# A macaron block on one core: the last three pairs of jobs, not two, by seven block products

**Trace summary.** One profiled execution on the slowest core, in us unless ns is written; L12 is line 12 of the kernel. 1 busy time (PEld: TensorE's weight loads), 2 busy tenths in 40 slices (PEclk: granted clock), 3 DMA queues, 4 the chain that ended last, 5 costly groups with the idle time before them and its releaser, 6 DMA issues.

```text
span 529.9 us, 8357 instructions
## 1 busy us (share of the span) xinstructions
PE 517.8 (98%) x3166; PEld 313.3 (59%) x3166; DVE 396.6 (75%) x700; ACT 261.6 (49%) x460; POOL 183.0 (35%) x191
## 2 busy tenths in 40 slices
PE   8999998999999999999999999999989899999997
PEld 7444465556566565655656656566555455566686
DVE  8987685746988979698896969879665668565552
ACT  3896653546244353525436353452753965544510
POOL 1877396535243141524314143342501550000000
PEclk9999999999999999999999999999999999999999
DMA  7802010201102010110201101030261054000012
GB/s 264 333 1 41 0 26 17 40 1 22 20 1 40 2 37 4 21 22 1 41 1 21 19 6 36 1 79 1 63 117 41 1 84 97 0 8 35 0 41 81
DMA packets 45041, 22.06 MB, mean 42 GB/s; under 512 B 38828, under 2 KB 41672, under 8 KB 45000
## 3 DMA queue, kind: packets, MB, share of 16 engines
q1 hardware_dynamic: 45000, 21.52, 15.8%
HBM read 7.88 MB, written 4.19 MB: 23 GB/s over the span
## 4 chain that ended last, share of the span: by engine, by line
PE 80%; DVE 9%; ACT 4%; issue 3%; POOL 2%; DMA 1%; SPq 0%; DVEq 0%; ACTq 0%; POOLq 0%
PE Dn L692 24%; PE G L675 13%; PE U L675 13%; PE T L675 11%; PE U L716 5%; PE G L716 5%; PE T L716 4%; DVE a L1226 2%; ACT xn L819 1%; DVE xhl L1123 1%; PE Dn L709 1%; PE T L692 1%; PE G L692 1%; ACT sil L1004 1%; DVE wn L1284 1%
## 5 line engine op out<-in xcount | busy, mean ns | idle before, releaser
L692 PE MATMUL Dn<-wdn,act 128*128 128x256 f16 x1272 | 156.2, 273 | 1.1 <-DVE wdn L1100 0.6
L952 ACT ACTIVATE act<-a 128x512 f16<-128x512 f32 x116 | 73.2, 631 | 163.0 <-DVE a L1226 152.2
L692 PEld LDWEIGHTS Dn<-wdn,act 128*128 128x128 f16 x1272 | 124.2, 98 | 38.7 <-issue 1.4
L675 PE MATMUL G<-xT,wug 128*128 128x512 f16 x402 | 98.1, 379 | 2.8 <-DMA xT<-xhl 1.8
L1231 DVE SCALAR_TENSOR_TENSOR act<-act,a 128x512 f16<-128x512 f16 x116 | 100.5, 867 | 0.1
L675 PE MATMUL U<-xT,wug 128*128 128x512 f16 x402 | 97.7, 379 | 0.0
L1226 DVE SCALAR_TENSOR_TENSOR a<-U,beta,sil 128x512 f32<-128x512 f32 x67 | 49.9, 745 | 48.8 <-ACT sil L1004 27.7
L675 PE MATMUL T<-xT,wug 128*128 128x512 f16 x348 | 79.8, 379 | 0.0
L675 PEld LDWEIGHTS U<-xT,wug 128*128 128x128 f16 x402 | 39.3, 98 | 47.2
L675 PEld LDWEIGHTS G<-xT,wug 128*128 128x128 f16 x402 | 38.9, 98 | 39.8 <-DMA xT<-xhl 2.8
L1004 ACT ACTIVATE sil<-G,sug 128x512 f32<-128x512 f32 x67 | 45.5, 679 | 21.3 <-PE G L675 21.3
(11 more groups left out here) (208 smaller groups left out, 631.7 us busy)
## 6 DMA issues: line engine op xcount, KB each, us to landing
xs<-in_L_attn_x_dram SPq DMA_DIRECT2D x7, 512.0 KB, 11.5
out_dram<-xs SPq DMA_DIRECT2D x14, 256.0 KB, 2.0
wn<-in_L_ffn_W_up_dram SPq DMA_DIRECT2D x4, 256.0 KB, 5.3
wn<-in_L_ffn_W_gate_dram SPq DMA_DIRECT2D x4, 256.0 KB, 5.5
wds<-in_L_ffn_W_down_dram SPq DMA_DIRECT2D x2, 512.0 KB, 7.3
xs<-in_L_attn_x_dram SPq DMA_DIRECT2D x2, 256.0 KB, 3.0
out_dram<-xs SPq DMA_DIRECT2D x4, 128.0 KB, 1.9
xT<-xhl SPq DMA_TRANSPOSE x23, 3.0
```

Source lines behind the costliest of these rows:

```text
L675: mm = pe.matmul(banks[bank_of(K)][:, :], wug[:, kind, w, kb, c * P:(c + 1) * P], xT[:, fs, h, :, kb, :], start=(n == 0), stop=(n == 5))
L692: mm = pe.matmul(into[t // 2][:, (t % 2) * D:(t % 2 + 1) * D], acts[SLOT_OF[K]][:, a, t * P:(t + 1) * P], wdn[:, c, w, :], start=(c == 0 a ...
L952: sc.activation(acts[SLOT_OF[K]][:, HI], a32[:, N % NB, :], ACT.Copy, scale=1.0 / LO_UP)\
```

**Timings so far.**

| | before |
|---|---|
| time, median of 3 runs | 531.77 us (531.75 to 531.78) |
| the profiled execution's own time | 531.64 us |
| span of the profile | 529.9 us |
| TensorE (PE) busy | 517.8 us, 98% |
| VectorE (DVE) busy | 396.6 us, 75% |
| ScalarE (ACT) busy | 261.6 us, 49% |
| GpSimd (POOL) busy | 183.0 us, 35% |
| share of PE in the chain that ended last | 80% |
| mean granted TensorE clock | 1.00 |

**Reference program.**

```python
def ffn(x):                       # x: (16*256, 256)
    x = fwht(x * SU_ug) / SCALE
    x_up   = x @ W_up.T   * (Wscale_ug[:INTER] * SCALE)      # INTER = 1024
    x_gate = x @ W_gate.T * (Wscale_ug[INTER:] * SCALE)
    x = fwht(silu(x_gate) * x_up * SU_dp) / SCALE
    return x @ W_down.T * (Wscale_dp * SCALE)

def mix(x):                       # Wr, Wc: upper triangular, with decays
    return einsum('bes,st->bet', x, Wr + Wc) + bias

x = x + 0.5 * ffn(layernorm(x))
x = x + mix(layernorm(x))
x = x + 0.5 * ffn(layernorm(x))   # x: (16, 256, 256), float32
```

**Patch.** Jobs 10 to 15 are now done as three pairs of block products, where jobs 12 to 15 were done as two; jobs 0 to 9 stay as they were. The down product stays 11 chunks behind. The mixing of groups 0 to 6 runs in jobs 3 to 9, and that of the last group (7) inside steps 0 to 2 of the first pair. The first pair's rows (groups 2 and 3) are normalised in jobs 8 and 9, group 3 with a buffer and semaphores of its own (`XTRA`), and its units are made in job 9. TensorE waits for each unit where it is first used, and no longer for all seven at a pair's start. In the pairs, ScalarE normalises half a group at a time. Some buffers share storage with others; the bias sum goes into `xs` in place.

```diff
-    PREP, MIX = 0, 1
-
-
-    MIX_JOB = [3, 4, 5, 6, 7, 8, 9, 10]
+    PREP, MIX, XTRA = 0, 1, 2
+
+
+    MIX_JOB = [3, 4, 5, 6, 7, 8, 9]
...
-    NJC = 12
+    NJC = 10
     KC = NJC * NC
-    NP = 8
+    NP = 12
+    NS = NP // 4
+    D_SLOTS = [(1, 1, 1, 0), (1, 1, 1, 0), (1, 1, 1, 0), (1, 1, 0, 0), (1, 1, 1, 1), (1, 1, 1, 1), (0, 1, 2, 1),
+               (1, 1, 1, 1), (0, 1, 2, 1), (1, 1, 1, 1), (0, 1, 2, 1), (1, 1, 1, 1)]
+    EVICT_IN = {6: NJC, 8: NJC + 1, 10: NJC + 2}
     NSTEP = 6
     C11, C12, C22, C21 = range(4)
-    A11, A12, A22, S1, S3, S2, S4 = range(7)
+    A11, S1, S2, A12, S3, S4, A22 = range(7)
+    S_MADE = {S1: 1, S2: 2, S3: 3, S4: 4}
+    IN_ORDER = [[A22, S1, A11, A12, S3, S2, S4]] + [[A11, S1, S2, A12, S3, S4, A22]] * (NS - 1)
     T1, T2, T3, T4 = range(4)
...
-        S_OF = {S1: wn8[:, 0], S2: wn8[:, 1], S3: wn8[:, 2], S4: wn8[:, 3]}
+        wb6 = wb[:, :, :, :, :].rearrange("p a b c d -> p (a b c d)").rearrange("p (u s) -> p u s", u=6)
+        S_OF = [{S1: a[:, 0], S2: a[:, 1], S3: a[:, 2], S4: a[:, 3]} for a in (wb6, wn8, wn8)]
+        xn_of = [xn[:, PREP], xn[:, MIX], xn_x]
+        mixv_last = xT[:, :, :, :, :, :].rearrange("p a h t k s -> p (a h t k s)").bitcast(F32)\
+            .rearrange("p (b t d) -> p b t d", b=2, t=TT)[:, 0]
...
+        XS_OF.append(XS_OF[0])
+        GROUPS = [(2 + 2 * i, 3 + 2 * i) for i in range(NS)]
+        B_KIND = [XTRA] + [MIX] * (NS - 1)
+        B_LN = [0] + [NGRP + i for i in range(NS - 1)]
+
+        def x_source(i, u):
+            if u in S_OF[i]:
+                return S_OF[i][u].rearrange("p (t k) -> p t k", t=TT)
+            k, half_d = {A11: (PREP, 0), A12: (PREP, 1), A22: (B_KIND[i], 1)}[u]
+            return xn_of[k][:, :, P * half_d:P * half_d + P]
+
+        def unit_at(n):
+            return n // XU, IN_ORDER[n // XU][n % XU]
+
+        def place_of(i, u):
+            return XU * i + IN_ORDER[i].index(u)
...
             for j in range(1, NJC):
                 transpose_rows(j, j % 2)
-                if j >= NGRP + 2:
-                    store(j - 2)
             for u in range(XU):
                 transpose_unit(u)
             store(NJC - 2)
             sp.wait_ge(up_done, KC)
+            sp.wait_ge(x_mix, NGRP)
             for u in range(XU):
                 transpose_unit(XU + u)
-            for j in range(NJC - 1, NJ - 1):
+            store(NJC - 1)
+            store(NJC)
+            sp.wait_ge(step4_done[GATE], 4)
+            sp.wait_ge(step4_done[UP], 4)
+            for u in range(XU):
+                transpose_unit(2 * XU + u)
+            for j in range(NJC + 1, NJ - 1):
...
             def mix_bias(g):
                 pool.wait_ge(x_ffn, g * TT + TT)
-                pool.wait_ge(x_mix, g)
-                pool.tensor_tensor(mixx, xs[:, g, :, :],
+                pool.wait_ge(xn_ready[MIX], g * TT + TT)
+                pool.tensor_tensor(xs[:, g, :, :], xs[:, g, :, :],
                                    bias[:, :].unsqueeze(1).to_broadcast([P, TT, D]), ALU.add).then_inc(bias_added, 1)
...
+            def half_rows(k, h):
+                return xn_of[k][:, :, P * h:P * h + P]
+
+            def x_first_sum(i):
+
+                b = B_KIND[i]
+                if i:
+                    pool.wait_ge(mixu_ready, 2 * NGRP)
+                if i == 2:
+                    pool.wait_ge(xl_ready, XU * i)
+                pool.wait_ge(xn_ready[b], (B_LN[i] + 1) * TT)
+                pool.tensor_tensor(x_source(i, S1), half_rows(b, 0), half_rows(b, 1), ALU.add).then_inc(s_ready, 1)
+
+            def x_other_sums(i):
+
                 pool.wait_ge(xn_ready[PREP], (NJC + i + 1) * TT)
-                pool.wait_ge(xn_ready[MIX], (NGRP + i + 1) * TT)
-
-                def half_rows(k, h):
-                    return xn[:, k, :, P * h:P * h + P]
-
-                pool.tensor_tensor(x_source(S1), half_rows(MIX, 0), half_rows(MIX, 1), ALU.add).then_inc(s_ready, 1)
-                pool.tensor_tensor(x_source(S3), half_rows(PREP, 0), half_rows(MIX, 0), ALU.subtract)\
+                pool.wait_ge(s_ready, 4 * i + 1)
+                pool.tensor_tensor(x_source(i, S2), x_source(i, S1), half_rows(PREP, 0), ALU.subtract)\
                     .then_inc(s_ready, 1)
-                pool.wait_ge(s_ready, 4 * i + 1)
-                pool.tensor_tensor(x_source(S2), x_source(S1), half_rows(PREP, 0), ALU.subtract).then_inc(s_ready, 1)
-                pool.wait_ge(s_ready, 4 * i + 3)
-                pool.tensor_tensor(x_source(S4), half_rows(PREP, 1), x_source(S2), ALU.subtract).then_inc(s_ready, 1)
+                if i:
+                    pool.wait_ge(x_mix, NGRP)
+                pool.tensor_tensor(x_source(i, S3), half_rows(PREP, 0), half_rows(B_KIND[i], 0), ALU.subtract)\
+                    .then_inc(s_ready, 1)
+                pool.wait_ge(s_ready, 4 * i + 2)
+                pool.tensor_tensor(x_source(i, S4), half_rows(PREP, 1), x_source(i, S2), ALU.subtract)\
+                    .then_inc(s_ready, 1)
 
             for j in range(NJC):
                 g = MIX_OF.get(j)
+                if j == NJC - 2:
+                    ln_scalars(XTRA, 0)
                 if 1 <= j:
                     ln_scalars(PREP, j + 1)
                 if j == 1:
@@ -550,16 +588,27 @@
                     w_combos(1, GATE)
                 if g is not None:
                     ln_scalars(MIX, g)
+                    if j == NJC - 1:
+                        x_other_sums(0)
+                    mix_weight(g, 0, xn[:, MIX], mixp, (xn_ready[MIX], g * TT + TT), mixp_ready)
                     mix_bias(g)
-                    mix_weight(g, 0, xn[:, MIX], mixp, (xn_ready[MIX], g * TT + TT), mixp_ready)
                     mix_weight(g, 1, mixv, mixv, (mixv_ready, 2 * g + 2), mixv_weighted)
-            ln_scalars(MIX, NGRP)
-            x_combos(0)
+                if j == NJC - 2:
+                    x_first_sum(0)
+            g = NGRP - 1
+            ln_scalars(MIX, g)
+            mix_weight(g, 0, xn[:, MIX], mixp, (xn_ready[MIX], g * TT + TT), mixp_ready)
             ln_scalars(PREP, NJC + 1)
-            ln_scalars(MIX, NGRP + 1)
-            x_combos(1)
-            for u in range(XU):
-                x_unit_lo(pool, XU + u)
+            mix_bias(g)
+            mix_weight(g, 1, mixv_last, mixv_last, (mixv_ready, 2 * g + 2), mixv_weighted)
+            for i in range(1, NS):
+                ln_scalars(MIX, B_LN[i])
+                if i > 1:
+                    ln_scalars(PREP, NJC + i)
+                x_first_sum(i)
+                x_other_sums(i)
+                for u in range(XU):
+                    x_unit_lo(pool, XU * i + u)
...
+            def unit_in(kind, v, u):
+
+                if kind == GATE and v % 4 == 0:
+                    n = place_of(v // 4, u)
+                    pe.wait_ge(xS_in[n % len(stage)], 16 * (n // len(stage) + 1))
+
             def step_1(kind, v):
 
                 bank, x_of = KINDS[kind], XS_OF[v // 4]
                 freed = silu_ready if kind == GATE else a32_ready
-                pe.wait_ge(freed, KC + 4 * (v - 1) + C11 + 1 if v else KC - 2)
+                last_in_bank = [max(K for K in range(KC) if bank_of(K) == b) for b in range(NB)]
+                pe.wait_ge(freed, KC + 4 * (v - 1) + C11 + 1 if v else last_in_bank[0] + 1)
+                unit_in(kind, v, A11)
                 product(bank[v % 2], blocks(kind, v, "B11"), x_of[A11], True).then_inc(step1_done[kind], 1)
-                pe.wait_ge(freed, KC + 4 * (v - 1) + C12 + 1 if v else KC)
+                pe.wait_ge(freed, KC + 4 * (v - 1) + C12 + 1 if v else last_in_bank[2] + 1)
+                unit_in(kind, v, S1)
                 product(bank[2], combos(kind, v, T1), x_of[S1], True).then_inc(step1_done[kind], 1)
...
-                if v % 4 == 0:
-                    for i in range(len(stage)):
-                        units = [n for n in range(XU * (v // 4 + 1)) if n % len(stage) == i]
-                        pe.wait_ge(xS_in[i], 16 * len(units))
                 step_1(GATE, v)
                 if v:
                     step_3(UP, v - 1)
-                downs(0 if v == 6 else 1)
+                downs(D_SLOTS[v][0])
                 step_2(GATE, v)
                 if v:
                     step_4(UP, v - 1)
-                downs(1)
+                downs(D_SLOTS[v][1])
                 step_3(GATE, v)
                 step_1(UP, v)
-                downs(0 if v == 3 else 2 if v == 6 else 1)
+                downs(D_SLOTS[v][2])
                 step_4(GATE, v)
                 step_2(UP, v)
-                downs(0 if v < 4 else 1)
+                downs(D_SLOTS[v][3])
...
-            def x_unit_hi(n):
-
-                i, u = divmod(n, XU)
+            def x_unit_hi(i, u):
+
+                n = place_of(i, u)
                 if u in (A11, A12):
                     sc.wait_ge(xn_ready[PREP], (NJC + i + 1) * TT)
                 elif u == A22:
```

(163 more changed lines are left out.)

16 lines of the change are left out of this document (1 added, 15 removed).

**Outcome.** Slower: a run takes 1.8% more time than it did.

The changed kernel takes 541.64 us (540.90 to 542.03, median of 4 runs) and the kernel before 531.76 us: a ratio of 1.0184, 95% interval 1.0171 to 1.0197. It is slower by 9.9 us, where 526.4 us was forecast.

What follows compares the result with a forecast made beforehand. TensorE was taken to bound the kernel where the change acts. 531.8 - 5.2 (matmuls saved) - 2.8 (waits gone) + 2.6 (new waits) = 526.4 us, range 524.2 to 529.6.

Steps and rivals of the forecast that it cites:

- 24 matmuls fewer, worth 5.2 us: Jobs 10 and 11, gate and up: 168 matmuls as block products instead of 192, saving 5.2 us on TensorE's path.
- The wait of 1.34 us at the pairs' start and the 1.42 us for ScalarE's copy go, 2.8 us together: TensorE's waits for transposed inputs when pairs begin (1.34 us) and for ScalarE's copy (1.42 us) both vanish, saving 2.8 us.
- New waits of 2.5 to 3 us for the last group's mixing moved into the pair: Pair steps 0 to 2: TensorE's adds queue behind VectorE's scans and statistics, costing 2.5 to 3 us, further pair entry included.
- some 10 us more work against 13.94 us busy of 25: VectorE in pair steps 0 to 2: last group's mixing adds some 10 us to 13.94 busy of 25; fits in sum.
- the forecast's scans of 1.20 us: Last group's mixing on VectorE, inside pair steps 0 to 2: four scans, each taken as 1.20 us.
- The strongest way to the other side: Scans delay adds several us in steps 1 and 2, third pair's units late: waits 8 us or more, about 533; slower 0.05.

**Why the prediction was wrong.**

The forecast was 526.4 us (range 524.2 to 529.6), and the changed kernel took 541.64 us, against 531.76 us before. **The main cause is VectorE: its queue grew too long in the ordinary jobs with mixing, in job 9 and inside the first pair, in part because GpSimd's instructions blocked it there, and TensorE waited for it.** From 60 us on the trace has 16.7 us of TensorE's waits, where the kernel before had 6.1 us. Two parts of the change are worth 12.2 us of the time, by runs: with the bias sum alone put back to its old place and into a buffer the kernel took 536.66 us (5.0 less), with the last group's mixing alone cut to 8 columns 534.67 us (7.0 less), and with both 529.45 us, below the kernel before.

- **24 matmuls fewer, worth 5.2 us: held.** From the second pair's start the changed kernel has one more pair to its end than the kernel before had, and needed 57.3 us more for it; two ordinary jobs at 31.2 us are 62.4 us, 5.1 us more.
- **The wait of 1.34 us at the pairs' start and the 1.42 us for ScalarE's copy go, 2.8 us together: missed.** The wait for a transposed unit did go. But TensorE waited 1.83 us for ScalarE's copy at the new pair's start (4.56 us with the bias put back), 1.29 us for a copy in step 1, and 1.05 us at the pair's end. In front of these copies ScalarE had waited 1.79, 2.97 and 2.45 us for VectorE; in step 1 it then still normalised half a group (1.08 us) first, and at the pair's end it made two high halves of units (1.2 us). So halving the normalising did not take it out of the copy's way.
- **New waits of 2.5 to 3 us for the last group's mixing moved into the pair: mis-sized.** That the adds which TensorE waits for would stand behind scans and statistics was right, and so was the place. But it cost 7.0 us. The forecast had set some 10 us more work against 13.94 us busy of 25 and called it a fit; the pair's VectorE was busy 51.4 of 62 us afterwards. In step 1 the forecast's scans of 1.20 us were not all of that length: one took 2.72 us beside GpSimd's weighting, and a low half 2.39 us beside its bias sum, 3.2 us that the sum had at nothing. A queue does not need to be full to cost time, if the add that TensorE waits for stands at its end.
- **The step that failed by omission: the ordinary jobs.** The forecast looked at the pair only and took jobs 0 to 9 as unchanged. Their matmuls are unchanged, but not GpSimd's order in them: the bias sum goes into x in place, has to wait for ScalarE's reads of x, and so stands behind the first weighting. There it meets VectorE's instruction for the low half of an activation, which took 2.83 us instead of 0.68. A mixing job has eight such instructions; in the kernel before one of them was lengthened by GpSimd in this way, now two are. The job went from 31.2 to 31.8 us. With this move alone made in the kernel before, that kernel took 538.81 us where it took 531.72 us: 7.1 us from one instruction a job, moved.
- **Also passed over: jobs 8 and 9 carry both a group's mixing and the making of the first pair's units.** In the kernel before the units were made in job 11, which had no mixing. In job 8 GpSimd's first sum for the units met two of VectorE's scans, which took 3.40 us where two take 2.33. With the bias sum put back and the last group's mixing cut, TensorE still waited 1.08 us in job 9 and 4.56 us at the pair's start; cutting VectorE's low halves of the units short took 2.0 us off the 529.45 us (527.43 us), and cutting GpSimd's three sums short, instead of that, 2.3 us (527.12 us). What the two would do together was not run. The forecast had no term for this, and the run at 529.45 us is still 3.0 us above it.
- **A gain that the forecast did not name:** the changed kernel is 2.8 us ahead by job 2. Two waits of TensorE are gone, 0.62 us for the down weights (ScalarE's last scaling of them is done a place earlier) and 1.84 us for the transposed rows of job 2 (the split is made a chunk earlier). No run undid these two alone.
- **The clock took some as well.** The mean granted clock of the profiled execution is 0.994 and was 1.00, and TensorE's busy time fell by 1.0 us only (517.8 to 516.8), though 5.2 us of matmuls were gone. Behind the 3.50 us wait six matmuls took 2.56 us, from start to start, that take 1.29 us elsewhere, which is the lower of the two levels, 1.2 GHz; the granted clock was 0.79 from 318 to 326 us, and 0.72 from 378 to 384 us. Over the span the missing 0.6% is at most 3.2 us. The two waits of over 3 us, 3.50 and 3.36, both were followed by such a slow stretch, so they cost more than their length. No run separates this part.

The strongest way to the other side had been put at 533 us, by scans that hold up the adds in steps 1 and 2 and late units of the third pair. The scans did; the third pair's units were not late: no wait of TensorE stands in the trace behind 397.84 us. The measured time lies 8.6 us above that way too, since it had nothing in the ordinary jobs.

On the collision the Trainium skill, page "SBUF — State Buffer", section "Who interferes with whom", says that a VectorE instruction with two SBUF inputs contends with a GpSimd instruction that reads SBUF, that the lock is exclusive, and that "Issue order, not op shape, decides who blocks." The trace agrees: the low half (two SBUF inputs) ended 0.55 us behind GpSimd's instruction both times in job 7, and the eviction from PSUM, which has one SBUF input, took its usual 1.65 us for four beside the bias sum of the kernel before. By that rule GpSimd can be the one blocked, and it was: the bias sum, started while VectorE's split of x was under way, took 3.33 us where it takes 2.36.

**What to carry to other kernels.**

Where TensorE sets the time and another engine feeds it, a change is to be costed on the feeder's queue, job by job, before the matmuls saved are counted: a buffer given up for space can move an instruction to where it meets another engine's, and 2.1 us more on VectorE in a job with 4.6 us of idle time was enough to cost 0.6 us in every job and several in the fullest. GpSimd's long elementwise work did no harm here beside VectorE instructions that read PSUM, and blocked those with both inputs in SBUF. Work put into a stage because an engine has idle time there should go behind the operation that the critical engine waits for next, not in front of it; no run here tried such an order.

**What the runs showed of the hardware.**

GpSimd's elementwise instruction of 1,024 columns did not slow VectorE's low half by a share but by all of what was left of it: 2.83 and 2.41 us for 0.68. The two effects of the change added up within the spread of the runs (12.0 us against 12.2 together), though they share one queue.

It works the other way round too, and on short instructions. GpSimd's power of 4 columns (it makes the inverse root of the variance) took 1.46 to 1.47 us in job 7 of the changed kernel and 1.01 to 1.02 us before. Both engines in that place, first after, then before:

```profile
275.76 0.68 DVE L1308 SCALAR_TENSOR_TENSOR act<-act,a 128x512 f16<-128x512 f16 x1
275.85 1.47 POOL L472 TENSOR_TENSOR rstd<-ve,mhalf 128x4 f32<-128x4 f32 x1
```

```profile
275.36 1.02 POOL L445 TENSOR_TENSOR rstd<-ve,mhalf 128x4 f32<-128x4 f32 x1
275.89 0.68 DVE L1231 SCALAR_TENSOR_TENSOR act<-act,a 128x512 f16<-128x512 f16 x1
```

In the eight traces of this case (from 60 us on) all 72 powers that started while a low half was under way took 1.41 to 1.47 us, and all 104 others 1.01 to 1.02 us, also those that started beside VectorE's product with the silu, which has one input in PSUM. The low half itself kept its 0.68 us. It kept them also where it started 0.5 us into a power (the second pair of lines), so a power does not hold VectorE up for all of its length, as the long sums do. What these 0.45 us cost the kernel was not looked at.
